# Norm scale and bias moved from the weights to the transposed tile in PSUM, with the setup spread over the first tiles

### What does this kernel compute?

```python
xn = layernorm(x, norm_scale, norm_bias)
q = xn @ Wq + bq
k = xn @ Wk + bk
v = xn @ Wv + bv
k = where(mask, -inf, k); v = where(mask, 0, v)        # mask of the token
q = softmax(q, axis=head_columns)                       # per token and head
k = softmax(k, axis=tokens)                             # per column
attn = einsum('bhse,bhsd->bhed', k, v)
y = einsum('bhtd,bhed->bhte', q, attn)
scale, shift = split(silu(emb) @ film_emb_W + film_emb_b)
h = layernorm(y, film_norm_scale, film_norm_bias) * (1 + scale) + shift
out = x + silu(h) @ film_out_W + film_out_b
```

### What does the change do?

Wk and Wq are split as they are, without the norm's scale. Scale and bias are applied to each transposed tile in PSUM by four ScalarE activations of 128 columns; the first tile's transposes lie in two banks, and ScalarE and VectorE take one each. Only Wv keeps its scaled form and its bias sum; both are made one part per step. TensorE runs 18 extra matmuls of the identity before the first projection. Bias rows are loaded later and straight into their place, the embedding's split and the masked `cv_c` move from VectorE to GpSimd, and VectorE's step takes the running column maximum one tile later. Batch 0's loops of the first stage are unrolled.

```diff
-        bkq_b = {"k": z32[:, 8, :], "q": z32[:, 9, :]}
-        nbW = {"k": z32[:, 4:8, :], "q": eq[:, 4:8, :], "v": k32[:, 4:8, :]}
+        nbW_v = [z32[:, tile, :] for tile in (15, 14, 10, 11)]
...
+        first_zT = [PS[:, bank, 0:D // 2].rearrange("p (c t) -> p c t", t=P) for bank in (4, 6)]
...
-            sp.dma_start(bkq_b["k"], bk.partition_broadcast(P)).then_inc(bkq_in, 16)
...
+                    load_p1(2, 0)
+                    sp.dma_start(mask_i[:, :, :], mask.rearrange("b (p i) -> p b i", i=TILES)).then_inc(mask_in, 16)
+                    sp.dma_start(ck_b[:, :], bk.partition_broadcast(P)).then_inc(bkq_in, 16)
+                    load_p1(3, 1)
+                    sp.dma_start(cq_b[:, :], bq.partition_broadcast(P)).then_inc(bkq_in, 16)
...
+                    split_emb()
...
+                    if b == 0 and 4 <= i <= 6:
+                        nb_sum(i - 3)
+                    if b == 0 and i == 8:
+                        cv_masked()
+                    if b == 0 and 8 <= i <= 11:
+                        wo_low_part(i - 8)
...
+            def wk_high_part(c):
+                act.wait_ge(w_in["k"][c], 16)
+                a.activation(Wh["k"][:, c, :], w_raw["k"][:, c, :], ACT.Copy).then_inc(wk_high, 1)
...
+            def norm_affine(tile, u):
+
+                act.wait_ge(t_done, tile + 1)
+                for c in range(C):
+                    cols = PS[:, 4 + u, c * P:(c + 1) * P]
+                    a.activation(cols, cols, ACT.Identity, bias=nb_c[:, c:c + 1],
+                                 scale=ns_c[:, c:c + 1]).then_inc(xnT_ready, 1)
...
                 def zT_high(i, u):
-                    act.wait_ge(t_done, n0 + i + 1)
+                    norm_affine(n0 + i, u)
+                    act.wait_ge(xnT_ready, C * (n0 + i + 1) - C // 2)
...
-                    zT_high(0, 0)
-                    high_parts("k")
+                    wk_high_part(0)
+                    wk_high_part(1)
+                    act.wait_ge(vec_ready, 1)
+                    act.wait_ge(t_done, 1)
+                    for c in range(C // 2):
+                        cols = first_zT[0][:, c, :]
+                        a.activation(cols, cols, ACT.Identity, bias=nb_c[:, c:c + 1],
+                                     scale=ns_c[:, c:c + 1]).then_inc(xnT_ready, 1)
+                    act.wait_ge(xnT_ready, C // 2)
+                    a.activation(zT_h[:, 0, 0:C // 2, :], first_zT[0], ACT.Copy).then_inc(zTh_first, 1)
+                    act.wait_ge(xnT_first, C // 2)
+                    a.activation(zT_h[:, 0, C // 2:C, :], first_zT[1], ACT.Copy).then_inc(zTh_first, 1)
+                    wk_high_part(2)
+                    wk_high_part(3)
+                    for c in range(C):
+                        wq_high_part(c)
                     zT_high(1, 1)
-                    high_parts("q")
-                    nb_times("k")
-                    nb_times("q")
+                    silu_emb()
                     zT_high(2, 0)
-                    nb_times("v")
...
+                    if b == 0 and i == 2:
+                        nb_times_v(0)
+                        nb_times_v(1)
+                    if b == 0 and 3 <= i <= 4:
+                        nb_times_v(i - 1)
+                    if b == 0 and 4 <= i <= 7:
+                        scale_v(i - 4)
+                    if b == 0 and 7 <= i <= 10:
+                        wo_high_part(i - 7)
...
+            for c in range(C // 2):
+                k = C // 2 + c
+                v.tensor_scalar(first_zT[1][:, c, :], first_zT[1][:, c, :], ns_c[:, k:k + 1], nb_c[:, k:k + 1],
+                                ALU.mult, ALU.add).then_inc(xnT_first, 1)
+            wk_low_part(0)
+            for half in range(2):
+                dve.wait_ge(zTh_first, half + 1)
+                cs = slice(half * C // 2, (half + 1) * C // 2)
+                v.tensor_tensor(zT_l[:, 0, cs, :], first_zT[half], zT_h[:, 0, cs, :].bitcast(F32),
+                                ALU.subtract).then_inc(zTl_first, 1)
...
                 def dve_step(i, u):
                     stats(b, i + 2, u)
+                    if b == 0 and isinstance(i, int) and i == 2:
+                        k_max_first_two()
+                    else:
+                        k_max(b, i - 1)
+                    normalize(b, i + 2, u)
                     zT_low(b, i + 1, 1 - u)
-                    normalize(b, i + 2, u)
-                    k_and_sums(i, u)
+                    k_keep(b, i, u)
+                    sums(i - 1, 1 - u)
...
                     q_out(i, u)
...
+            def warm(n):
+                for _ in range(n):
+                    nc.tensor.matmul(PS[:, 1, 0:P], ident[:, :], ident[:, :], start=True, stop=True)
...
             pe.wait_ge(ident_s, 2)
+            warm(5)
             pe.wait_ge(vec01_in, 32)
             nc.tensor.transpose(PS[:, 7, 0:2 * C], vec_rows, ident[0:2 * C, 0:2 * C]).then_inc(vecT, 1)
-            transpose_z(0, 0, 0)
+            warm(6)
+            pe.wait_ge(z_ready, 1)
+            for c in range(C):
+                last = nc.tensor.transpose(first_zT[c // 2 % 2][:, c % 2, :], z32[:, 0, c * P:(c + 1) * P], ident[:, :])
+            last.then_inc(t_done, 1)
...
                 if b == 0:
-                    transpose_z(0, 1, 1)
+                    warm(7)
                     for c in range(C):
+                        pe.wait_ge(zTl_first, 1 + c // 2)
+                        pe.wait_ge(wk_low, c + 1)
...
                     last.then_inc(k_done, 1)
+                    transpose_z(0, 1, 1)
                     project_q(0, 0)
-                    pe.wait_ge(consts, 1)
                     project_k(1, 1)
-                    bias_rows(0, "k", 6)
                     transpose_z(0, 2, 0)
                     project_q(1, 1)
-                    bias_rows(1, "q", 7)
...
                 def p1_step(i, u):
+                    if b == 0 and i == 8:
+                        pe.wait_ge(cv_s, 2)
                     transpose_z(b, i + 1, 1 - u)
                     project_k(i, u)
+                    if b == 0 and i == 7:
+                        vectors_and_cv(5)
                     transpose_e(i - 2, u)
                     project_q(i, u)
```

More of the change, by code:

```diff
@@ L333, in _, with wo_low_part, nb_sum, split_emb @@
                             base=DH - 1, pattern=[[DH, HB], [0, DH]], channel_multiplier=-1).then_inc(head_s, 1)
[L336 to L346, removed]
+            def wo_low_part(c):
+                pool.wait_ge(wo_high, c + 1)
+                g.tensor_tensor(Wl["o"][:, c, :], w_raw["o"][:, c, :], Wh["o"][:, c, :].bitcast(F32),
+                                ALU.subtract).then_inc(wo_low, 1)
+            def nb_sum(c):
+                pool.wait_ge(nbW_s, c + 1)
+                pool.wait_ge(nbsum_s, c - 1)
+                g.tensor_tensor(nbW_v[0], nbW_v[0], nbW_v[c], ALU.add).then_inc(nbsum_s, 1)
+            def split_emb():
+                pool.wait_ge(emb_ready, B)
+                g.memset(emb_wide[:, :, :, :], 0.0).then_inc(emb_s1, 1)
+                g.tensor_copy(emb_hl[:, :, 0, :], emb_g[:, :, :]).then_inc(emb_s1, 1)
+                pool.wait_ge(emb_s1, 2)
+                g.tensor_tensor(emb_hl[:, :, 1, :], emb_g[:, :, :], emb_hl[:, :, 0, :].bitcast(F32),
+                                ALU.subtract).then_inc(emb_s1, 1)
+                g.tensor_copy(emb_hl[:, :, 2, :], emb_g[:, :, :]).then_inc(emb_s1, 1)
+                g.tensor_copy(emb_hl[:, :, 3, :], emb_wide[:, :, 0, :]).then_inc(emb_s1, 1)
+            def cv_masked():
+                pool.wait_ge(cv_s, 2)
+                g.tensor_tensor(cvm[:, :, :],
+                                same_head[:, :, :].rearrange("p h d -> p (h d)").unsqueeze(1).broadcast_to([P, C, P]),
+                                cv_c[:, :].unsqueeze(2).broadcast_to([P, C, P]), ALU.mult).then_inc(cvm_s, C)
             for b in range(B):
@@ L370, in _ @@
                     rstd_x(1, 1)
+                    split_emb()
                     rstd_x(2, 0)
-                    nb_sum(1, "q")
                     rstd_x(3, 1)
                     q_shift(0, 0)
-                    nb_sum(2, "v", range(1, 2))
+                    q_shift(1, 1)
+                    q_norm(0, 0)
                 else:
@@ L379, in _ @@
                     rstd_x(3, 1)
[L380 to L383, removed]
+                    q_norm(0, 0)
+                    q_shift(1, 1)
+                for i in range(2, 4 if b else TILES - 4):
                     rstd_x(i + 2, i % 2)
[L385 to L388, removed]
+                    if b == 0 and 4 <= i <= 6:
[4 more added lines that the diff above has]
+                        wo_low_part(i - 8)
                     q_norm(i - 1, 1 - i % 2)
                     q_shift(i, i % 2)
[L391 to L395, removed]
+                if b:
+                    with pool.Fori(2, TILES // 2 - 2) as pair:
+                        for u in range(2):
```

(197 more changed lines are left out.)

61 lines of the change are left out of this document (19 added, 42 removed).

### Where does the old version spend its time?

One profiled execution on the slowest core, in us unless ns is written; L12 is line 12 of the kernel. 1 busy time (PEld: TensorE's weight loads), 2 busy tenths in 40 slices (PEclk: granted clock), 3 DMA queues, 4 the chain that ended last, 5 costly groups with the idle time before them and its releaser, 6 DMA issues.

```text
span 476.2 us, 7468 instructions
## 1 busy us (share of the span) xinstructions
PE 455.2 (96%) x2334; PEld 373.0 (78%) x2334; DVE 340.1 (71%) x604; ACT 214.2 (45%) x415; POOL 278.9 (59%) x328
## 2 busy tenths in 40 slices
PE   4997999999999999999999999999999999999996
PEld 2765788878877678888878878888788888888884
DVE  5779888886799946655665888888778762755553
ACT  4763222222687744555542222222166652655552
POOL 2467544441799713887773344444368980678872
DMA  7701111100222410233442111110100000133333
GB/s 249 283 24 44 38 45 34 42 22 1 88 86 71 156 44 23 103 120 132 134 140 82 46 44 44 45 44 24 44 1 0 1 1 1 45 134 129 124 124 111
DMA packets 19400, 34.81 MB, mean 73 GB/s; under 512 B 2572, under 2 KB 2600, under 8 KB 19368
## 3 DMA queue, kind: packets, MB, share of 16 engines
q1 hardware_dynamic: 19352, 34.38, 21.6%
q10 hardware_dynamic: 16, 0.00, 0.0%
HBM read 25.99 MB, written 8.39 MB: 72 GB/s over the span
## 4 chain that ended last, share of the span: by engine, by line
PE 75%; DVE 11%; POOL 5%; ACT 4%; issue 3%; DVEq 1%; DMA 1%; ACTq 0%; POOLq 0%
PE PS L1088 20%; PE PS L1090 19%; PE PS L1089 19%; PE PS L1094 8%; PE PS L1306 6%; DVE zT_low L899 2%; PE PS L1259 2%; DVE z L698 1%; ACT z L659 1%; DVE ek_low L887 1%; DVE colbuf L895 1%; POOL rstd L355 1%; POOL eq L360 1%; DVE q_max L730 1%; POOL ek_low L430 1%
## 5 line engine op out<-in xcount | busy, mean ns | idle before, releaser
L659 ACT ACTIVATE z<-PS,filmB,filmA 128x128 f32<-128x128 f32 x128 | 48.1, 456 | 50.8 <-PE PS L1094 50.7
L365 POOL TENSOR_TENSOR exp_q<-exp_q,rq 128x512 f32<-128x512 f32 x26 | 27.3, 1050 | 67.7 <-DVE rq L738 67.7
L404 POOL TENSOR_TENSOR z_low<-z,z_high 128x512 fp32r<-128x512 f32 x32 | 45.6, 1431 | 27.4 <-ACT z_high L578 27.4
L1088 PE MATMUL PS<-Wo_high,ek_high 128*128 128x512 f32 x128 | 53.0, 414 | 1.5 <-POOL ek_low L430 0.8
L516 ACT ACTIVATE exp_q<-eq 128x512 f32<-128x512 f32 (+1 forms) x32 | 20.2, 631 | 71.8 <-PE PS L1094 49.3
L1006 DVE TENSOR_TENSOR z<-PS,z 128x512 f32<-128x512 f32 x32 | 22.1, 690 | 40.5 <-PE PS L1090 40.5
L1088 PE MATMUL PS<-ek_high,z_high 128*128 128x512 f32 x128 | 50.8, 397 | 0.0
L1088 PE MATMUL PS<-Wk_high,zT_high 128*128 128x512 f32 x120 | 50.5, 421 | 0.1
L1090 PE MATMUL PS<-Wo_high,ek_low 128*128 128x512 f32 x128 | 50.3, 393 | 0.0
L1089 PE MATMUL PS<-Wo_low,ek_high 128*128 128x512 f32 x128 | 50.0, 391 | 0.0
L1090 PE MATMUL PS<-ek_high,z_low 128*128 128x512 f32 x128 | 50.0, 390 | 0.0
(11 more groups left out here) (149 smaller groups left out, 1053.0 us busy)
## 6 DMA issues: line engine op xcount, KB each, us to landing
xs<-in_x SPq DMA_DIRECT2D x62, 256.0 KB, 2.5
out<-z SPq DMA_DIRECT2D x32, 256.0 KB, 2.0
z<-in_L_cond_film_emb_W SPq DMA_DIRECT2D x16, 256.0 KB, 2.5
k<-in_L_cond_Wk SPq DMA_DIRECT2D x4, 256.0 KB, 4.9
k<-in_L_cond_Wq SPq DMA_DIRECT2D x4, 256.0 KB, 6.4
eq<-in_L_cond_Wv SPq DMA_DIRECT2D x1, 1024.0 KB, 9.1
eq<-in_L_cond_film_out_W SPq DMA_DIRECT2D x1, 1024.0 KB, 9.3
z<-in_x SPq DMA_DIRECT2D x2, 256.0 KB, 2.7
```

The costliest lines, as they stand in the source:

```text
L365: g.tensor_tensor(heads(es[:, :]), heads(es[:, :]), per_head(rq[:, u, :]), ALU.mult).then_inc(en_ready, 1)
L404: g.tensor_tensor(z_l[:, i % RING, :], z32[:, i, :], z_h[:, i % RING, :].bitcast(F32), ALU.subtract).then_inc(zl_ready, 1)
L659: a.activation(s32[:, u, cols], PS[:, T_BANK[u], cols], ACT.Silu, bias=filmB[:, c, b:b + 1], scale=filmA[:, c, b:b + 1]).then_inc(silu_rea ...
L1088: nc.tensor.matmul(out_ps, lh, rh, start=start, stop=False)
```

### What were the times without the change?

| what | value |
|---|---|
| median of three runs | 477.24 us (477.06 to 478.32) |
| profiled execution's own time | 477.96 us |
| its span | 476.2 us |
| TensorE busy | 455.2 us, 96% |
| VectorE busy | 340.1 us, 71% |
| GpSimd busy | 278.9 us, 59% |
| ScalarE busy | 214.2 us, 45% |
| a 128x128 activation out of PSUM (L659), mean | 456 ns |
| chain that ended last: PE, DVE, POOL, ACT | 75%, 11%, 5%, 4% |

### Did it help?

New time over old: 1.0159, so slower.

The changed kernel takes 484.93 us (484.72 to 486.12, four runs) against 477.15 us for the kernel before, measured beside it; the ratio is 1.0159, with a 95% interval of 1.0145 to 1.0173. The profiled execution has a span of 483.0 us, against 476.2.

The account below looks back on a forecast made before the run. TensorE was taken to bound the kernel, busy 455.2 of 476.2 us, with about 21 us open. Gains of 2.1 + 0.9 + 4.0 = 7.0 us took 477.2 us to about 470.3, range 467.3 to 474.5.

Parts of the forecast that it names:

- the size of the gain in the opening: Opening and batch 0's first tiles: 2.1 + 0.9 + 4.0 = 7.0 us gained, though the start at 9.54 us hardly moves.
- a faster pace of the first eleven matmuls: First projections: eighteen warming matmuls let eleven matmuls take 2.5 us instead of 4.6, so 2.1 us gained.
- two bias-row matmuls that go: Opening: two bias-row matmuls, 0.87 us, go, with VectorE's scaled splits and row sums behind them; 0.9 us in the sum.
- 4.0 of the 5.4 us that TensorE waited between 26 and 60 us: TensorE's waits for normalized tiles and softmax parts during setup: four of 5.4 us expected back as setup work moves.
- in the settled steps nothing changes: Settled steps: nothing to be had, since from 60 to 80 us TensorE is busy all 20.00 us, VectorE 17.15, ScalarE 5.15.
- GpSimd has room for the setup: Between 26 and 60 us: setup moves to ScalarE and GpSimd or into later steps, which have room.
- kept off the settled steps: Settled steps of about 6.4 us: four activations per tile add 1.8 us of ScalarE, busy a quarter, and stay off the path.
- kept off the path at the passage to batch 1: Passage to batch 1: the added 1.8 us of ScalarE per tile stays off the path, though nearly not here.
- The strongest way to the slower side: Longer chain transpose, affine, high, low misses each projection by 0.3 us in some 30 tiles, 9 us; about 479 us; slower: 0.06.

### Why was the prediction wrong?

I forecast 470.3 us (467.3 to 474.5) and 90% for faster; it is 484.9 us. By VectorE's copies of k, the changed kernel gains 7.5 us in the opening, loses 7.7 in the next eight steps of batch 0, 2.1 at the passage to batch 1, and 5.4 from there to batch 1's last tile.

**What held: the size of the gain in the opening.** The forecast was 7.0 us of gain: 2.1 for a faster pace of the first eleven matmuls, 0.9 for two bias-row matmuls that go, 4.0 of the 5.4 us that TensorE waited between 26 and 60 us. By tile 4 of batch 0 VectorE is 7.5 us ahead (its copy of k starts at 44.10 us against 51.63), and in the best of the runs, told below, it is 6.6 us ahead at batch 0's last tile. The first projections run at 0.23 us a matmul where they ran at 0.43, and they start at 9.48 us, within 0.1 us of before.

**That the sum came out is in part luck.** The first projection ends 1.6 us earlier, not 2.1. Each of the two bias rows took TensorE 0.87 us, so 1.7 us went and not 0.9: the row "20.15 0.87 ... x2" is the k row alone, and the q row follows at 24.05 us. But new waits for the first tiles' longer chain took most of that back: when TensorE has projected k of tile 2, it is only 1.6 us ahead (26.24 against 27.84 us), where the sum has 3.0. The waits gave more than the 4.0 forecast. By the k projection of tile 5 TensorE is 7.9 us ahead (47.25 against 55.19), 1.2 of it only because the products for `cv_c` were put off behind tile 7, which leaves some 5 us of waits. One of the three waits counted, 2.1 us, names no engine in its row; in the chain of the kernel before, VectorE makes `cv_c`, its masked form, a low part and the normalized tile in it. (477.2 less 7.0 is 470.2, not 470.3.)

**The step that failed: that in the settled steps nothing changes.** I read from 60 to 80 us that TensorE was busy all 20.00 us, took the step as bound by TensorE alone, and asked only whether ScalarE had room. VectorE's reordered step was priced only as a rival, through the chain transpose, affine, high, low. But close under TensorE's step of 6.41 us lay a second limit, the loop between VectorE and GpSimd (q maximum, shift, epsilon, rstd, normalize, k, sums, q), one turn of which took 6.07 us. The reorder took the 0.68 us column maximum off this loop and put the 0.69 us low part on it, which costs 0.18 us; and it moved the maximum beside GpSimd's epsilon operation, which went from 0.19 to 0.64 us. That makes 6.70 us a turn, and the loop, not TensorE, now sets the step. This is the main cause of the slowdown: VectorE's steps of batch 1 went from 6.23 to 6.68 us on average, TensorE's from 6.41 to 6.70, and with only the order put back 10.3 us of the time came back.

The runs show it from four sides. With VectorE's order of before put back, and all the rest of the change kept, the kernel took 474.7 us. The kernel before with this reorder alone took 487.0 us. With the column maximum cut to 16 columns in its new place it took 474.8 us; the epsilon operation was 0.19 us, and the turn 6.25 us. With the maximum whole and the low part in front of normalize it took 473.6 us; the epsilon operation was still at 0.64 us, but the turn was 6.10 us. So neither half by itself makes the loop longer than TensorE's step; only the two together do.

**A second step that failed: that GpSimd has room for the setup.** It has time, but its side work in batch 0 starts within 0.1 us of VectorE's normalize, which then took 1.50 us instead of 0.55 in six of eight tiles, with 1.25 in another. Batch 0's steps of 7.12 us come from both failures. With VectorE's order back they took 6.63 us, some 4 us less in eight steps; with the side work also held until normalize is done, 6.41 us, and the kernel went from 474.7 to 472.5 us.

**The affine was rightly kept off the settled steps, and wrongly kept off the path at the passage to batch 1.** Leaving it out did not move a settled step (6.68 us with and without), but from batch 0's last tile to tile 1 of batch 1 it takes 148.6 us without it and 150.7 with it. There VectorE's low parts wait for ScalarE, and 2.1 us are lost. The best of the runs, with VectorE's order of before and the side work held back, is 6.6 us ahead of the kernel before at batch 0's last tile, 4.5 at tile 1 of batch 1 and 4.8 at the end. The passage is thus nearly all that keeps it, at 472.5 us, above the forecast.

**The strongest way to the slower side** was stated as 479 us by a longer chain through the affine, which would make TensorE miss each projection. The side was right and the mechanism was not: the low part waited for no affine in the settled steps of batch 1.

### What carries over to other kernels?

When the busiest engine is full, look for loops between the others that take nearly as long: add up one turn of each, from an operation back to the same operation of the next step, and compare it with the step. Here 6.07 us stood under 6.41, and 0.63 more was enough.

An operation moved into its engine's waiting time isn't free if it slows one on another engine, above all a tiny one on such a loop. The column maximum, with both operands in SBUF, did so to the epsilon operation. The low part, which reads one operand from PSUM, filled the same wait without doing so (0.19 us). Side work for GpSimd was better begun after VectorE's normalize than together with it.

### What did the hardware show that I had not expected?

A GpSimd operation on one element per partition was made 0.45 us longer by a VectorE operation on 512 (0.64 us instead of 0.19), and a VectorE normalize of 0.55 us was made 0.95 us longer by a GpSimd operation that started 0.06 us earlier (1.50 us). In both it is the later one that is held: normalize was done at 50.93 us, 0.28 us after GpSimd's operation ended at 50.65.

A wait of TensorE can be followed by a loss of its own. In the changed kernel TensorE idled 2.0 us for the last tile's z at the end of batch 1's projections, and then the granted clock was halved for a while. Busy time by stretch, the columns as before:

```profile
344.00:346.00 2.00, 2.00 (x8) 1.60 (x8) 1.97 (x4) 1.97 (x6) 0.41 (x1) 0.78 0.70 223
346.00:348.00 2.00, 2.00 (x6) 1.54 (x5) 0.75 (x2) 0.24 (x1) 0.96 (x1) 0.50 0.10 39
```

A granted clock of 0.50 is 1.2 GHz, and matmuls come every 0.43 us instead of 0.23. About eight of them ran so, some 1.6 us by eight times 0.20. In the kernel with VectorE's order of before TensorE had no such wait there (0.6 us of idle time from 330 to 340 us), and the clock stayed at 1.00. But the wait does not always bring it: in the kernel before with the reorder alone TensorE idled 2.3 us at the same place and the clock stayed at 1.00 there, while it fell to 0.50 from 44 us on, right behind a wait of 2.1 us; the same wait of 2.1 us in the kernel before, without the reorder, left it at 1.00. So what tips it stays open.
